# Attention of eight heads: scores from 64-row operands and four heads at a time

## What was changed

The scores of a pair of heads now come from operands of 64 partitions each: Q and K stay as the projection leaves them (head 2p in partitions 0 to 63, head 2p+1 in 64 to 127), and each of the three products hi·hi, hi·lo, lo·hi is a matmul of its own, alternating between the two heads, which write to different PSUM banks. Four heads ("a quad") have their scores at once in four banks, and their transposes are written back into the same banks. The crosswise transfer, the zeroes and the half-partition copies fall away. The side pieces stand in three places of each quad, and the transposes that open the next half's projections ("turns") move to the end of the half before.

```diff
+QUAD = 4
+QUADS = H // QUAD
 SIDE_PIECES = [
-    ([(0, 0), (0, 1), (1, 0), (1, 1)], []),
-    ([(2, 0)], [(2, 1)]),
-    ([(3, 0)], [(3, 1)]),
-    ([(4, 0)], [(4, 1)]),
-    ([(5, 0)], [(5, 1)]),
-    ([(6, 0)], [(6, 1)]),
-    ([(7, 0)], []),
-    ([(7, 1)], []),
+    ([(2, 0), (2, 1), (3, 0)], [(3, 1), (4, 0)], [(4, 1)]),
+    ([(5, 0), (5, 1), (6, 0)], [(6, 1), (7, 0), (7, 1)], []),
 ]
-SIDE_SPLITS = [[0, 1], [], [2], [3], [4], [5], [6], [7]]
+SIDE_SPLITS = [([2], [3], [4]), ([5], [6, 7], [])]
+TURNS = [(0, 0), (0, 1), (1, 0), (1, 1)]
...
-        q_hi = {a: sb(f"q{a}_hi", [P, H, N], F32R) for a in (1, 2)}
-        q_cross = {a: sb(f"q{a}_cross", [P, H, N], F32R) for a in (1, 2)}
-        k_both = {a: sb(f"k{a}_both", [P, H, N], F32R) for a in (1, 2)}
+        q_hi = {a: sb(f"q{a}_hi", [P, PAIRS, N], F32R) for a in (1, 2)}
+        q_lo = {a: sb(f"q{a}_lo", [P, PAIRS, N], F32R) for a in (1, 2)}
+        k_hi = {a: sb(f"k{a}_hi", [P, PAIRS, N], F32R) for a in (1, 2)}
+        k_lo = {a: sb(f"k{a}_lo", [P, PAIRS, N], F32R) for a in (1, 2)}
...
-        probs = sb("probs", [P, NT, N])
-        probs_t_hi = sb("probs_t_hi", [P, NT, N], F32R)
-        probs_t_lo = sb("probs_t_lo", [P, NT, N], F32R)
+        shared = (nc.sbuf_base + 31) // 32 * 32
+        probs = sb("probs", [P, QUAD, NT, N])
+        assert nc.sbuf_base == shared + 4 * QUAD * NT * N
+        probs_t_hi = sb("probs_t_hi", [P, QUAD, NT, N], F32R)
+        probs_t_lo = nc.alloc_sbuf_tensor_at("probs_t_lo", [P, QUAD, NT, N], F32R, offset=shared)
...
-        scores_ps = [ps(f"scores_ps{i}") for i in range(2)]
-        probs_t_ps = [ps(f"probs_t_ps{i}") for i in range(2)]
+        quad_ps = [ps(f"quad_ps{i}") for i in range(QUAD)]
...
-            def cross_queries(side):
-                sp.wait_ge(s_hi, side.first + 5)
-                hold(sp, s_passed["sp"])
-                for a in range(2):
-                    own, other = slice(a * HD, (a + 1) * HD), slice((1 - a) * HD, (2 - a) * HD)
-                    sp.dma_start(q_cross[side.slot][other, a::2, :].bitcast(F32),
-                                 q_hi[side.slot][own, a::2, :].bitcast(F32)).then_inc(s_q_crossed, 16)
...
-            def scores(h, u):
-                g = h.head0 + u
-                if u == 0:
+            def scores(h, p):
+                if p == 0:
                     first = Side(h.att, h.batch, h.par).first
                     pe_eng.wait_ge(s_hi, first + 6)
                     pe_eng.wait_ge(s_lo, first + 6)
-                    pe_eng.wait_ge(s_q_crossed, 32 * (h.pos + 1))
-                at_least(pe_eng, s_exp, g - 1)
+                if p % 2 == 0:
+                    at_least(pe_eng, s_pt_lo, h.head0 + 2 * p)
                 for t in range(NT):
-                    out, q = scores_ps[u % 2][:, t * N:(t + 1) * N], (slice(None), u, slice(t * P, (t + 1) * P))
-                    mm(out, q_cross[h.slot][q], k_both[h.slot][:, u, :], start=True, stop=False)
-                    last = mm(out, q_hi[h.slot][q], k_both[h.slot][:, u, :], start=False, stop=True)
+                    s = slice(t * P, (t + 1) * P)
+                    for q, k in ((q_hi, k_hi), (q_hi, k_lo), (q_lo, k_hi)):
+                        for a in range(2):
+                            own, bank = slice(a * HD, (a + 1) * HD), quad_ps[2 * (p % 2) + a]
+                            last = mm(bank[:, t * N:(t + 1) * N], q[h.slot][own, p, s], k[h.slot][own, p, :],
+                                      start=q is q_hi and k is k_hi, stop=q is q_lo)
                 last.then_inc(s_scores, 1)
             def transpose_probs(h, u):
-                g = h.head0 + u
-                pe_eng.wait_ge(s_exp, g + 1)
+                pe_eng.wait_ge(s_exp, h.head0 + u + 1)
                 for j in range(NT):
                     for t in range(NT):
-                        last = tr(probs_t_ps[u % 2][:, j * N + t * P:j * N + (t + 1) * P],
-                                  probs[:, t, j * P:(j + 1) * P], ident[:, :])
+                        last = tr(quad_ps[u % QUAD][:, j * N + t * P:j * N + (t + 1) * P],
+                                  probs[:, u % QUAD, t, j * P:(j + 1) * P], ident[:, :])
                 last.then_inc(s_probs_t, 1)
-            def weigh_values(h, u):
-                g = h.head0 + u
-                if u == 0:
+            def weigh_values(h, p):
+                if p == 0:
                     first = Side(h.att, h.batch, h.par).first
                     pe_eng.wait_ge(s_hi, first + GROUPS)
                     pe_eng.wait_ge(s_lo, first + GROUPS)
-                if u % 2 == 0:
-                    at_least(pe_eng, s_heads_t, h.pos * PAIRS + u // 2)
-                pe_eng.wait_ge(s_pt_hi, g + 1)
-                pe_eng.wait_ge(s_pt_lo, g + 1)
-                out = heads_ps[:, (u % 2) * N:(u % 2 + 1) * N]
-                for j in range(NT):
-                    mm(out, v_both[h.slot][:, j, u, :], probs_t_hi[:, j, :], start=j == 0, stop=False)
-                    last = mm(out, v_both[h.slot][:, j, u, :], probs_t_lo[:, j, :], start=False, stop=j == NT - 1)
-                last.then_inc(s_pv, 1)
+                at_least(pe_eng, s_heads_t, h.pos * PAIRS + p)
+                for a in range(2):
+                    u = 2 * p + a
+                    pe_eng.wait_ge(s_pt_hi, h.head0 + u + 1)
+                    pe_eng.wait_ge(s_pt_lo, h.head0 + u + 1)
+                    out = heads_ps[:, a * N:(a + 1) * N]
+                    for j in range(NT):
+                        v = v_both[h.slot][:, j, u, :]
+                        mm(out, v, probs_t_hi[:, u % QUAD, j, :], start=j == 0, stop=False)
+                        last = mm(out, v, probs_t_lo[:, u % QUAD, j, :], start=False, stop=j == NT - 1)
+                    last.then_inc(s_pv, 1)
...
+            def side_pieces(h, q, place):
+                if h.side is not None:
+                    for j, c in SIDE_PIECES[q][place]:
+                        side_piece(h.side, j, c)
             def half(h):
-                for u in range(H):
-                    scores(h, u)
-                    if u == 0 and h.side is not None:
-                        for j, c in SIDE_PIECES[u][0]:
+                for q in range(QUADS):
+                    scores(h, 2 * q)
+                    scores(h, 2 * q + 1)
+                    if q == 0 and h.own_turn:
+                        for j, c in TURNS:
                             side_piece(h.side, j, c)
-                    if u % 2 == 0 and u >= 4:
-                        transpose_heads(h, u // 2 - 2)
-                    elif u % 2 == 0 and h.before is not None:
-                        transpose_heads(h.before, PAIRS - 2 + u // 2)
-                    if u and h.side is not None:
-                        for j, c in SIDE_PIECES[u][0]:
-                            side_piece(h.side, j, c)
-                    if u >= 2:
-                        weigh_values(h, u - 2)
-                    elif h.before is not None:
-                        weigh_values(h.before, H - 2 + u)
-                    if u:
-                        transpose_probs(h, u - 1)
-                    elif h.before is not None:
-                        transpose_probs(h.before, H - 1)
-                    if h.side is not None:
-                        for j, c in SIDE_PIECES[u][1]:
-                            side_piece(h.side, j, c)
+                    if q == 0 and h.before is not None:
+                        transpose_heads(h.before, PAIRS - 1)
+                    elif q:
+                        transpose_heads(h, 2 * q - 1)
+                    side_pieces(h, q, 0)
+                    for u in range(q * QUAD, (q + 1) * QUAD):
+                        transpose_probs(h, u)
+                    side_pieces(h, q, 1)
+                    weigh_values(h, 2 * q)
+                    side_pieces(h, q, 2)
+                    if q == QUADS - 1 and h.turn is not None:
+                        for j, c in TURNS:
+                            side_piece(h.turn, j, c)
+                    transpose_heads(h, 2 * q)
+                    weigh_values(h, 2 * q + 1)
...
-                        dst = k_both if j % 2 else q_hi
+                        dst = k_hi if j % 2 else q_hi
                         name = ("n2e" if side.att == 1 else "e2n") + ("_k_b" if j % 2 else "_q_b")
-                        for a in range(2):
-                            s = slice(a * HD, (a + 1) * HD)
-                            last = act.activation(dst[side.slot][s, 2 * ch + a, :], src[s, :], ACT.Identity,
-                                                  bias=col[name][s, ch:ch + 1])
+                        last = act.activation(dst[side.slot][:, ch, :], src, ACT.Identity, bias=col[name][:, ch:ch + 1])
...
             def exps(h, u):
-                g = h.head0 + u
-                act.wait_ge(s_max, g + 1)
-                at_least(act, s_probs_t, g)
+                act.wait_ge(s_max, h.head0 + u + 1)
```

(203 more changed lines are left out.)

32 lines of the change are left out of this document (7 added, 25 removed).

## The computation

```python
def _attn(q, k, v, mask):
    ...
    scores = jnp.einsum('bhid,bhjd->bhij', qh, kh) * SCALE
    scores = jnp.where(mask[:, None] > 0, scores, -jnp.inf)
    w = jax.nn.softmax(scores, axis=-1)
    out = jnp.einsum('bhij,bhjd->bhid', w, vh)
    ...
h = jnp.maximum(_layernorm(x, axis=-1), 0.0)
edge_features = _attn(eq, nk, nv, n2e_mask)
edge_features = _ln(edge_features + pe, norm1_g, norm1_b)
nq = _lin(pe, e2n_q_w, e2n_q_b)
ek = _lin(edge_features, e2n_k_w, e2n_k_b)
ev = _lin(edge_features, e2n_v_w, e2n_v_b)
node_updates = _attn(nq, ek, ev, incidence_matrix)
node_features = _ln(pe + node_updates, norm2_g, norm2_b)
h = jax.nn.gelu(_lin(node_features, ffn_w1, ffn_b1), approximate=False)
out = _ln(node_features + _lin(h, ffn_w2, ffn_b2), norm3_g, norm3_b)
```

## The kernel as it stood

| | before |
|---|---|
| time, median of 3 | 3618.16 us (3616.84 to 3618.47) |
| time of the profiled execution | 3619.46 us (span 3617.7 us) |
| TensorE matmuls, whole span | 3459.9 us busy (96%) |
| window 100 to 2050 us, TensorE | 1902.34 of 1950.00 us busy, granted clock 1.00 |
| the same, VectorE | 1713.98 us busy |
| the same, ScalarE | 1470.95 us busy |
| the same, GpSimd | 609.69 us busy |
| window 2250 to 3600 us, TensorE (feed-forward) | 1347.84 of 1350.00 us busy |

### One profiled run, no edit

How to read it: one execution, slowest core, us unless ns; L and a number is a source line. 1 busy time by engine, 2 the same in 40 slices (tenths; PEclk the granted TensorE clock), 3 DMA queues, 4 the chain that set the end, 5 groups by cost and what they waited for, 6 DMA issues and landing times. The chain is left out here.

```text
span 3617.7 us, 61881 instructions
## 1 busy us (share of the span) xinstructions
PE 3459.9 (96%) x21800; PEld 3105.6 (86%) x21800; DVE 2465.0 (68%) x5757; ACT 1799.7 (50%) x4510; POOL 1128.1 (31%) x893
## 2 busy tenths in 40 slices
PE   6899999999999999999999849999999999999997
PEld 5799999999999999999999748888888888888886
DVE  6788888888888888888888852444444444444443
ACT  4677777777777777777777641111111111111110
POOL 1233332333333233333233222333333333333334
PEclk8999999999999999999999979999999999999999
DMA  3122122221212122121222240111001000000010
GB/s 120 45 58 63 51 62 57 68 56 54 68 51 62 57 62 60 56 68 45 68 57 60 59 131 24 36 36 36 35 35 35 35 35 35 35 35 35 35 35 24
DMA packets 147389, 187.60 MB, mean 52 GB/s; under 512 B 9024, under 2 KB 90944, under 8 KB 147136
## 3 DMA queue, kind: packets, MB, share of 16 engines
q1 hardware_dynamic: 147136, 184.34, 16.7%
HBM read 100.43 MB, written 50.33 MB: 42 GB/s over the span
## 5 line engine op out<-in xcount | busy, mean ns | idle before, releaser
L562 PE MATMUL proj_ps<-matrices 128*128 128x256 f32 (+1 forms) x2560 | 823.3, 322 | 49.2 <-DVE k_both L880 34.1
L564 PE MATMUL proj_ps<-matrices 128*128 128x256 f32 (+1 forms) x2560 | 782.1, 305 | 0.0
L563 PE MATMUL proj_ps<-matrices 128*128 128x256 f32 (+1 forms) x2560 | 781.7, 305 | 0.0
L1309 ACT ACTIVATE hid<-hid_ps,b_c 128x512 f32<-128x512 f32 x256 | 176.6, 690 | 1175.5 <-PE hid_ps L1245 1175.5
L1341 DVE CAST hid_hi<-hid 128x512 fp32r<-128x512 f32 x256 | 156.4, 611 | 794.4 <-ACT hid L1309 794.2
L562 PEld LDWEIGHTS proj_ps<-matrices 128*128 128x128 f32 x2560 | 488.3, 191 | 76.3 <-issue 33.4
L564 PEld LDWEIGHTS proj_ps<-matrices 128*128 128x128 f32 x2560 | 488.9, 191 | 22.0
L563 PEld LDWEIGHTS proj_ps<-matrices 128*128 128x128 f32 x2560 | 490.2, 191 | 11.5
L767 ACT ACTIVATE probs<-scores_ps,neg_max 128x256 f32<-128x256 f32 x1024 | 476.5, 474 | 21.6 <-DVE neg_max L899 15.1
L776 ACT ACTIVATE probs_t_hi<-probs_t_ps 128x512 fp32r<-128x512 f32 x512 | 305.5, 597 | 343.5 <-PE probs_t_ps L632 343.5
L906 DVE TENSOR_TENSOR probs_t_lo<-probs_t_ps,probs_t_hi 128x512 fp32r<-128x512 f32 x512 | 353.0, 690 | 124.2 <-ACT probs_t_hi L776 116.7
(11 more groups left out here) (103 smaller groups left out, 7363.6 us busy)
## 6 DMA issues: line engine op xcount, KB each, us to landing
q_cross<-q_hi SPq DMA_DIRECT2D x128, 256.0 KB, 3.8
pe<-x SPq DMA_DIRECT2D x32, 512.0 KB, 4.2
pe_rows<-pe SPq DMA_DIRECT2D x32, 512.0 KB, 2.8
pe_again<-pe_rows SPq DMA_DIRECT2D x32, 512.0 KB, 3.7
node_rows<-rows SPq DMA_DIRECT2D x64, 256.0 KB, 2.9
z<-node_rows SPq DMA_DIRECT2D x16, 1024.0 KB, 5.7
xr<-x SPq DMA_DIRECT2D x16, 1024.0 KB, 7.7
out<-xr SPq DMA_DIRECT2D x64, 256.0 KB, 2.0
```

The costliest lines, as they stand in the source:

```text
L562: mm(out, stat_hi, mov_hi, start=first, stop=False)
L563: mm(out, stat_hi, mov_lo, start=False, stop=False)
L564: return mm(out, stat_lo, mov_hi, start=False, stop=last)
```

## Measured

Faster: a run takes 1.6% less time than it did.

| | before | after |
|---|---|---|
| time, median | 3618.31 us (3616.84 to 3620.25, 4 runs) | 3561.01 us (3560.27 to 3562.12, 4 runs) |
| span of the profiled execution | 3617.7 us | 3560.3 us |
| window 100 to 2050 us, TensorE busy | 1902.34 us | 1921.28 us |
| the same, VectorE busy | 1713.98 us | 1463.36 us |
| the same, ScalarE busy | 1470.95 us | 1260.03 us |

The ratio is 0.9842, 95% interval 0.9825 to 0.9859: 57 us less. It is all gained before the feed-forward part, whose first transposes start 59 us earlier (2105.10 us, before 2164.06). Timed from one batch's opening transposes (its "turn") to those of a later batch, a half takes 30.80 us ((1866.83 - 511.63) / 44), before 31.77 ((1858.02 - 523.53) / 42). In all tables and rows, "after" is the new kernel.

A forecast was written before the change was run, and what follows sets the result against it. The prediction took TensorE to set the pace, busy for 1902 of 1950 us at full clock. Its terms, 60 + 17 + 10 - 20, made 67 us less, to 3550 us, with 3490 to 3665 us as the range.

The forecast's parts named there:

- Scores, two matmuls side by side: Score block: a pair's two heads run side by side, 24 steps of 0.12 us per half instead of 32, 60 us gained.
- Changes of kind: TensorE's block edges: six fewer transpose blocks per half gain 34 us, entering and leaving 64-row blocks costs 17; 17 us gained.
- Waits: TensorE's 31 us of waiting for VectorE's split of K: fewer half-height copies relieve VectorE, 10 us gained.
- The chain of the quad: Each quad waits for four maxima, exponentials and copies in one row; side pieces almost cover it, 20 us lost.
- The way to the other side: Score block: 64-row matmuls run one after the other, 122 us more, about 3690 us; slower by over 0.2% given 0.23.

## Review

### Why the prediction was right, with two terms of the wrong size

**The main cause.** The kernel is 57 us faster chiefly because ScalarE and VectorE have less to do, not because TensorE has. Q and K are now copied over all 128 partitions at once; 8 instructions per half of 0.47 us on ScalarE and 8 of 0.48 us on VectorE fall away, and with them TensorE's waits for the next projection's PSUM bank. The kernel before with just that much less copying, in its old order and with its old scores, took 3570.56 us against 3617.19: 47 us. The rest is the score block: the new kernel with full-height scores of the old number took 3575.92 us, 15 us more than with 64-row pairs (11 us by the ratios to the kernel before, 0.9873 and 0.9842). 47 and 11 to 15 make 58 to 62, close to the 57 measured. What is left over would be the price of the new order of work: with as few copies and with full-height scores in both, the new order took 3575.92 us and the old one 3570.56, a half 31.05 and 30.99 us. That is up to 5 us lost, but the two intervals overlap, so it isn't shown. The two gains belong together in the program: 64-row operands are what makes the crosswise layout, and so the half-height copies, unnecessary.

**Scores, two matmuls side by side: right.** The prediction took 24 steps of 0.12 us for 48 matmuls, 60 us less. The trace shows pairs (x2) with starts 0.12 us apart. It was called the weakest term, and it came out as forecast. What lets two matmuls overlap is that they use different partitions: with all 128 partitions, two heads in different banks still took 0.24 us for two. Whether different banks are needed too wasn't tried. With one head's six matmuls ahead of the other's the kernel took 3602.24 us, 41 us more: in its trace three matmuls run alone at either end of each block of four heads, which makes 15 steps in place of 12.

**Changes of kind: the step that failed.** This term stood for going from transposes to other matmuls and from full height to half. The prediction gave 34 us for fewer blocks of transposes and took 17 for entering and leaving the 64-row blocks, 17 gained in all. Neither held. Blocks of transposes cost nothing as blocks: with five more of them per half the kernel took 3562.42 us, the same. The step of 0.21 us behind four transposes had been read as a switch; it is their own time, as a block of 16 shows, which is as long per transpose (1.75 us against 4 x 0.44). The changes of height, from 128 partitions to 64 and back, do cost: about 0.34 us per block by the timeline, 0.68 us per half, 44 us in all. The run with full-height scores bears it out: the pairs save 0.95 us per half and only 0.25 remain, so 0.70 us go to the switches. So the term is some 44 us lost where 17 gained stood. The Trainium skill, TensorEngine Tiling (Array Packing), Key Properties, says that changing the tiling mode, unlike changing the tile, drains TensorE; the trace agrees in that the steps at the edges are 0.21, 0.22 and 0.21 us instead of 0.12.

**Waits: too small by a factor of four to five.** The prediction took 10 us of the 31 us that TensorE waited for VectorE's split of K. The relief was worth 47. Two things were missed. It took a third of the waits where all of them went: none for that split is left in the window 200 to 2000 us, and all other waits there come to 2.9 us. And the waits were longer than the view says, as two rows of the timeline of the kernel before show:

```profile
1025.26 0.60 PE L659 MATMUL rows_ps<-ident,heads_t 128*128 128x128 f32 x4
1026.40 0.47 PE L562 MATMUL proj_ps<-matrices 128*128 128x512 f32 x1 [0.54 <-DVE k_both L880]
```

The view counts 0.54 us of idleness, from the modelled end of the last transpose. But without a wait the next matmul starts 0.35 us after such a block's first transpose, and here 1.14: 0.79 us were lost. That is one wait per half, and the half became 0.78 us shorter when the copies alone were taken away. The 57 waits of the window make 45 us, and the 61 of the whole execution 48, beside 47 measured. The distance of the starts would have told it beforehand.

**The chain of the quad: 20 us too dark, and yet the right worry.** The prediction took 20 us for waits for the maxima, exponentials and copies of four heads in a row. In steady state TensorE hardly waits for this chain. The waits that there are lie at the end of the stage, where ScalarE and VectorE also split the feed-forward's weights. The timeline of TensorE after shows the two longest, and ScalarE's what it did before the first:

```profile
2061.91 1.11 PE L645 MATMUL rows_ps<-ident,heads_t 128*128 128x128 f32 x4 [10.59 <-ACT heads_t L763]
...
2080.60 1.11 PE L645 MATMUL rows_ps<-ident,heads_t 128*128 128x128 f32 x4 [8.08 <-ACT heads_t L763]
```

```profile
2058.59 1.06 ACT L797 ACTIVATE matrices<-pe 128x1024 fp32r<-128x1024 f32 x1 [8.66 <-DMA pe<-ffn_w]
```

So the longest wait isn't the chain of the four heads: ScalarE sat 8.66 us until the feed-forward's weights had been transferred, and the copy that TensorE waited for stands behind them in its program. The kernel before has its own waits there, 26.4 us in 17 for VectorE between 2000 and 2250 us, against 29.5 us after for copies, exponentials and sums of heads, so that little is lost on balance. How thin the cover is in between, the half-height copies showed: with them put back, 3.8 us more work per half on each of the two engines, the new kernel took 3867.49 us, 306 us more, where the old order had carried the same work with 0.79 us of waiting per half. A half took 5.04 us longer (35.84 against 30.80). The waits seen are 2.8 us of it (141.8 us in the 50 halves of 1800 us); the other 2.2 us are about what the lower granted clock after the waits would take, 0.93 on average over these 1800 us against 1.00, by an estimate of 0.07 x 35.84 = 2.5 us.

**The sum.** 60 gained by pairs, 44 lost at the edges, 47 gained in waits make 63, against 67 forecast and 57 measured. That the forecast came so close was luck: two errors, 61 us too much for the changes of kind and 37 us too little for the waits, met with the 20 us of loss that did not come. The direction was sound; the attribution was not. The way to the other side, scores one after the other, was priced with 45 us given back by the other terms, at 3690 us. By the prediction's own terms 17 + 10 - 20 = 7 us come back, which would be near 3733 us; either lies above its range, which ended at 3665.

### What to carry to other kernels

When TensorE is at 97%, look at what its few waits cost by the distance of the starts, since the tail of a matmul hides part of each; making the engines that free its banks a little faster can be worth more than a shorter matmul sequence. Matmuls of 64 partitions in pairs pay only where a block saves more than its edges cost: here a block of 24 matmuls took 12 steps in place of 16, which saved 0.48 us, and gave 0.34 back. Before making work wait in larger groups, add up the chain on each in-order engine: this order without slack was fast until ScalarE and VectorE each got 3.8 us per half more.

### What the runs showed of the hardware

- Two matmuls of 64 partitions in different halves of the partitions and in different banks run in the time of one, here in fp32r: 0.12 us per pair of 256 columns.
- With one head's six matmuls ahead of the other's, the records have the seventh, the other head's first, start at 1008.75 us, right behind the third (1008.74) and before the fourth (1008.86); from then on the fifth runs beside the eighth, and so on. The starts are then not in the order of the program. The Trainium skill, TensorE: Matmul & The Clock Gate, Part 3: Packing small matmuls, has starts and ends strictly in program order; by these records the starts are not. Why the second head lags by three and not by none stays open.
- One wait of 1.9 us, before which TensorE had been busy for 15.7 of 16 us at a granted clock of 1.00, was followed by some 4 us at a granted clock down to 0.50, and by 0.98 after that. The kernel before, whose steady waits are of 0.5 to 0.6 us, had a granted clock of 1.00 in the window 1000 to 2000 us.
